# A two-layer crosscoder in one launch: recombination sums moved to accumulating transfers, the first and the last steps cut into pieces

### What is the reference?

```python
B, L, D, F = (512, 2, 1024, 4096)
f = relu(einsum('bld,ldf->bf', x, W_enc) + b_enc)
x_hat = einsum('bf,lfd->bld', f, W_dec) + b_dec
```

### What does the change do?

- After each dec2 and dec3 chunk VectorE makes two sums rather than seven (the PSUM banks 2 and 3); the five that read and write SBUF alone become accumulating transfers (`fold`) issued by GpSimd, in three dependent groups, and their consumers wait on `folded`. Signs move into `scale=-1.0` of ScalarE's copies and into later subtractions.
- The first pair of x and the first step's weights are loaded in pieces of 256 KB; the first product uses the first pieces alone, and the low parts of step 0 come ahead of the sums of step 1. The start has 12 rather than 8 warming matmuls.
- The last two steps run product by product (both steps' first, then their second), the last product after the first four of the last transposes, and the last sums wait for each product by itself.

```diff
...
     RAW = 4
-    WARM = 8
+    WARM = 12
     assert LAYERS == 2 and K == 2 * PAIRS * P and B == 512 and D == 2 * C and F == 8 * C
...
     COPIES = {"enc1": 3, "enc2": 0, "dec1": 3, "dec2": 2, "dec3": 2, "dec4": 0}
-    SUMS = {"enc1": 3, "enc2": 4, "dec1": 0, "dec2": 7, "dec3": 7, "dec4": 4}
+    SUMS = {"enc1": 3, "enc2": 4, "dec1": 0, "dec2": 2, "dec3": 2, "dec4": 4}
+
+    FOLDS = {"enc1": 0, "enc2": 0, "dec1": 0, "dec2": 5, "dec3": 5, "dec4": 0}
+    FOLDED = [16 * sum(FOLDS[ch[1]] for ch in CHUNKS[:n]) for n in range(len(CHUNKS) + 1)]
     COPIED = [sum(COPIES[ch[1]] for ch in CHUNKS[:n]) for n in range(len(CHUNKS) + 1)]
...
              "dec1": [(True, 1), (True, 2), (True, 3)],
-             "dec2": [(True, 1), (True, 2), (False, 1), (False, 3)],
-             "dec3": [(True, 1), (True, 2), (False, 1), (False, 3)]}
+             "dec2": [(True, 1), (True, 2), (False, 1), (False, 2)],
+             "dec3": [(True, 1), (True, 2), (False, 1), (False, 2)]}
     def dve_sums_of(s):
...
             if c == 0:
-                return 64, (T_PLACE if kind == "dec1" else 16), 20, 68
+                return 64, T_PLACE, 20, 68
             return 0, 8, 12, 4
-        U2, U3 = 24, 28
+        V_PLACE, U2, U3 = 16, 24, 28
         OUT_PLACE = 32
...
-            for s in range(RAW):
+
+            first_x, first_w = whole(X_PLACE[0]), slice(0, C)
+            sp.dma_start(first_x[:, 0, :], x_pairs[:, 0, 0, :]).then_inc(piece_loaded[0], 16)
+            sp.dma_start(w_pos(0, 0), w_enc[0:P, 0, first_w]).then_inc(piece_loaded[1], 16)
+            sp.dma_start(first_x[:, 1, :], x_pairs[:, 0, 1, :]).then_inc(x_loaded[0], 16)
+            sp.dma_start(w_pos(0, 1), w_enc[0:P, 1, first_w]).then_inc(piece_loaded[2], 16)
+            low = slice(PAIRS * P, (PAIRS + 1) * P)
+            sp.dma_start(w_pos(0, 3), w_enc[low, 1, first_w]).then_inc(w_loaded[0], 16)
+            sp.dma_start(w_pos(0, 2), w_enc[low, 0, first_w]).then_inc(w_loaded[0], 16)
+            for s in range(1, RAW):
                 load_x(s, X_PLACE[s], x_loaded[s])
...
+            def fold(dst, src):
+                pool.dma_start(whole(dst), whole(src), accum_op=ALU.add).then_inc(folded, 16)
+
+            for n, (_, kind, _, _, _) in enumerate(CHUNKS):
+                if not FOLDS[kind]:
+                    continue
+                y11, y12, y21, y22 = out_place(n)
+                pool.wait_ge(copied, COPIED[n + 1])
+                fold(y11, U2)
+                pool.wait_ge(summed, SUMMED[n + 1])
+                fold(U3, V_PLACE)
+                fold(y21, V_PLACE)
+                pool.wait_ge(folded, FOLDED[n] + 48)
+                fold(y12, U3)
+                fold(y22, U3)
+
...
                     act.wait_ge(summed, SUMMED[n])
+                    act.wait_ge(folded, FOLDED[n])
                 act.wait_ge(multiplied, BLOCKS[n * PAIRS + PAIRS - 1][0] - 2 + p + 1)
-                nc.scalar.copy(whole(dst), banks(p)).then_inc(copied, 1)
+                negative = kind != "enc1" and dst in (y22, U3)
+                nc.scalar.activation(whole(dst), banks(p), ACT.Copy,
+                                     scale=-1.0 if negative else 1.0).then_inc(copied, 1)
...
-            form_his(0, 0)
+            at, kh = pair_place(0, 0)
+            act.wait_ge(piece_loaded[0], 16)
+            nc.scalar.copy(forms[:, 0, 0, 0, :], place[:, at, :]).then_inc(begun_hi, 1)
+            act.wait_ge(piece_loaded[1], 16)
+            nc.scalar.copy(split(0, 0, 0)[:, 0:C], w_pos(0, 0)).then_inc(begun_hi, 1)
+            act.wait_ge(x_loaded[0], 16)
+            nc.scalar.copy(forms[:, 0, 0, 2, :], place[:, at + kh + 1, :]).then_inc(form_hi, 1)
+            act.wait_ge(form_summed, 1)
+            nc.scalar.copy(forms[:, 0, 0, 1:4:2, :], s_sum[:]).then_inc(form_hi, 1)
+            act.wait_ge(w_sums_done, 1)
+            nc.scalar.copy(split(0, 0, 0)[:, C:2 * C], w_pos(0, 1)).then_inc(hi_done, 1)
             for s in range(STEPS):
                 n, k = s // PAIRS, s % PAIRS
-                hi(s, 0)
+                if s:
+                    hi(s, 0)
                 if n and k == 1 and COPIES[CHUNKS[n - 1][1]] > 2:
...
                 elif kind in ("enc2", "dec4"):
-                    dve.wait_ge(multiplied, ready + (1 if k <= 2 else k - 1))
+                    if n < len(CHUNKS) - 1:
+                        dve.wait_ge(multiplied, ready + (1 if k <= 2 else k - 1))
+                    else:
+                        dve.wait_ge(multiplied, BLOCKS[STEPS - 3][1] + 2 * (1 if k <= 2 else k - 1))
+                    if kind == "dec4":
+                        dve.wait_ge(folded, FOLDED[n])
                     if k == 1:
                         op = add(y22, y12 if kind == "enc2" else y22, banks(0), sub)
+                    elif k == 2 and kind == "enc2":
+                        op = add(y21, y21, banks(0))
                     elif k == 2:
-                        op = add(y21, y21, banks(0))
+                        op = add(y21, banks(0), y21, sub)
                     elif k == 3:
...
                         dve.wait_ge(copied, COPIED[n])
+                        dve.wait_ge(folded, FOLDED[n])
                         dve.wait_ge(multiplied, ready + 3)
-                        op = add(y21, y22 if first else y21, banks(2))
-                    elif k == 2:
+                        op = add(y21, y22 if first else y21, banks(2), sub)
+                    else:
                         dve.wait_ge(copied, COPIED[n + 1])
-                        op = add(y11, y11, u2)
-                    elif k == 3:
                         dve.wait_ge(multiplied, ready + 4)
-                        op = add(u2, banks(3), u2, sub)
-                    elif k == 4:
-                        dve.wait_ge(summed, before + 3)
-                        op = add(u3, u2, u3, sub)
-                    elif k == 5:
-                        op = add(y21, y21, u2, sub)
-                    elif k == 6:
-                        dve.wait_ge(summed, before + 4)
-                        op = add(y12, u3, whole(out_place(n - 2)[1]) if first else y12)
-                    else:
-                        op = add(y22, u3, y22, sub if first else ALU.add)
+                        op = add(v, banks(3), u2, sub)
                 op.then_inc(summed, 1)
             nc.vector.memset(zeros[:], 0.0).then_inc(zeros_set, 1)
+            at, kh = pair_place(0, 0)
+            dve.wait_ge(begun_hi, 1)
+            add(forms[:, 0, 1, 0, :], place[:, at, :], forms[:, 0, 0, 0, :].bitcast(F32),
+                ALU.subtract).then_inc(begun_lo, 1)
+            dve.wait_ge(begun_hi, 2)
+            add(split(0, 0, 1)[:, 0:C], w_pos(0, 0), split(0, 0, 0)[:, 0:C].bitcast(F32),
+                ALU.subtract).then_inc(begun_lo, 1)
             form_sums(0, 0)
-            w_sums(0)
-            form_lo_direct(0, 0)
+            dve.wait_ge(piece_loaded[2], 16)
+            add(w_pos(0, 1), w_pos(0, 1), w_pos(0, 0)).then_inc(w_sums_done, 1)
+            dve.wait_ge(form_hi, 1)
+            add(forms[:, 0, 1, 2, :], place[:, at + kh + 1, :], forms[:, 0, 0, 2, :].bitcast(F32),
+                ALU.subtract)
             form_lo_sums(0, 0)
+            dve.wait_ge(hi_done, 1)
+            add(split(0, 0, 1)[:, C:2 * C], w_pos(0, 1), split(0, 0, 0)[:, C:2 * C].bitcast(F32),
+                ALU.subtract).then_inc(lo_done, 1)
+            dve.wait_ge(w_loaded[0], 32)
+            dve.wait_ge(w_sums_done, 1)
+            add(w_pos(0, 3), w_pos(0, 3), w_pos(0, 1)).then_inc(w_sums_done, 1)
+            dve.wait_ge(w_sums_done, 2)
+            add(w_pos(0, 2), w_pos(0, 2), w_pos(0, 3)).then_inc(w_sums_done, 1)
             for s in range(STEPS):
...
                     form_sums(r, i)
+                if s == 0:
+                    lo(s, 1)
                 if s + 1 < STEPS:
                     w_sums(s + 1)
-                lo(s, 0)
+                if s:
+                    lo(s, 0)
                 if k == 1 and kind in ("dec2", "dec3"):
                     take_out(n - 1, 2)
-                    take_out(n - 1, 3)
                 if k == 1 and kind == "enc1":
                     take_out(n - 1, 1)
-                lo(s, 1)
+                if s:
+                    lo(s, 1)
                 for r, i in FORMS_AT.get(s, ()):
...
                     take_out(n - 1, 3)
-                if k in (2, 3) and kind in ("dec2", "dec3"):
-                    take_out(n - 1, 2 * k)
-                    take_out(n - 1, 2 * k + 1)
             for m in range(1, 5):
...
         def _(pe):
-            def multiply(s):
+            def multiply(s, products):
                 n, k = s // PAIRS, s % PAIRS
                 r, kind, four, c, _ = CHUNKS[n]
-                if c == 0:
+                if c == 0 and s > 0:
                     pe.wait_ge(form_lo, form_counts(r, k))
-                for p in range(4 if four else 3):
+                for p in products:
                     q = p // 2
```

(25 more changed lines are left out.)

### What does the profiler show before the change?

How to read it: one execution, slowest core, us unless ns; L and a number is a source line. 1 busy time by engine, 2 the same in 40 slices (tenths; PEclk the granted TensorE clock), 3 DMA queues, 4 the chain that set the end, 5 groups by cost and what they waited for, 6 DMA issues and landing times.

```text
span 691.3 us, 7987 instructions
## 1 busy us (share of the span) xinstructions
PE 649.4 (94%) x2888; PEld 527.4 (76%) x2888; DVE 599.0 (87%) x773; ACT 339.2 (49%) x423; POOL 0.7 (0%) x6
## 2 busy tenths in 40 slices
PE   2989999999999999999999999998979998989996
PEld 0867888888878888888888888876757876767885
DVE  4999989879999858579994999999999999999844
ACT  3455335354564444556566665454444453454452
POOL 0000000000000000000000000000000000000000
PEclk9999999999999999999999999999999999999999
DMA  8966675665566564647455665654545554445524
GB/s 300 306 186 187 199 223 182 203 191 165 157 199 204 179 197 138 197 137 224 141 191 175 185 211 185 206 189 136 183 146 159 183 182 140 159 143 181 191 101 181
DMA packets 66518, 126.90 MB, mean 184 GB/s; under 512 B 4784, under 2 KB 4784, under 8 KB 66480
## 3 DMA queue, kind: packets, MB, share of 16 engines
q1 hardware_dynamic: 66480, 126.40, 56.9%
HBM read 122.18 MB, written 4.19 MB: 183 GB/s over the span
## 4 chain that ended last, share of the span: by engine, by line
PE 68%; DVE 25%; issue 4%; DMA 1%; ACT 1%; SPq 0%; DVEq 0%; ACTq 0%
PE sums L502 22%; PE sums L504 22%; PE sums L503 22%; DVE w_split L321 9%; DVE w_raw L321 5%; DVE place L321 5%; DVE forms L321 3%; PE sums L514 3%; DVE s_sum L321 3%; DMA w_raw<-w_enc 1%; ACT place L270 0%; ACT place L282 0%; ACT forms L250 0%; ACT w_split L232 0%; ACT forms L248 0%
## 5 line engine op out<-in xcount | busy, mean ns | idle before, releaser
L502 PE MATMUL sums<-w_split,forms 128*128 128x512 f32 x896 | 357.4, 399 | 34.8 <-DVE w_split L321 26.9
L232 ACT CAST w_split<-w_raw 128x1024 fp32r<-128x1024 f32 (+1 forms) x256 | 240.2, 945 | 297.1 <-PE sums L504 219.2
L504 PE MATMUL sums<-w_split,forms 128*128 128x512 f32 x896 | 352.0, 393 | 0.0
L503 PE MATMUL sums<-w_split,forms 128*128 128x512 f32 x896 | 351.8, 393 | 0.0
L321 DVE TENSOR_TENSOR w_split<-w_raw,w_split 128x1024 fp32r<-128x1024 f32 (+1 forms) x256 | 268.8, 1086 | 61.1 <-ACT w_split L232 61.0
L502 PEld LDWEIGHTS sums<-w_split,forms 128*128 128x128 f32 x896 | 169.8, 189 | 81.1 <-issue 29.6
L504 PEld LDWEIGHTS sums<-w_split,forms 128*128 128x128 f32 x896 | 169.8, 190 | 36.1
L503 PEld LDWEIGHTS sums<-w_split,forms 128*128 128x128 f32 x896 | 170.1, 190 | 33.5
L321 DVE TENSOR_TENSOR w_raw<-w_raw 128x512 f32<-128x512 f32 x256 | 176.2, 688 | 9.2 <-DMA w_raw<-w_enc 4.8
L321 DVE TENSOR_TENSOR place<-place,sums 128x1024 f32<-128x1024 f32 x28 | 32.5, 1214 | 8.1 <-PE sums L504 8.1
L321 DVE TENSOR_TENSOR place<-place 128x1024 f32<-128x1024 f32 x28 | 33.1, 1218 | 0.0
(11 more groups left out here) (16 smaller groups left out, 47.7 us busy)
## 6 DMA issues: line engine op xcount, KB each, us to landing
w_raw<-w_enc SPq DMA_DIRECT2D x96, 512.0 KB, 5.0
w_raw<-w_dec SPq DMA_DIRECT2D x96, 512.0 KB, 4.5
w_raw<-w_enc SPq DMA_DIRECT2D x32, 256.0 KB, 3.0
w_raw<-w_dec SPq DMA_DIRECT2D x32, 256.0 KB, 2.7
place<-xT SPq DMA_DIRECT2D x9, 512.0 KB, 7.6
outT<-place SPq DMA_DIRECT2D x16, 256.0 KB, 2.2
b_enc_sb<-b_enc SPq DMA_DIRECT2D x1, 16.0 KB, 8.8
b_dec_sb<-b_dec SPq DMA_DIRECT2D x1, 8.0 KB, 9.3
```

The costliest lines, as they stand in the source:

```text
L232: nc.scalar.copy(split(s, q, 0), w_pos(s, 2 * q, n)).then_inc(hi_done, 1)
L502: nc.tensor.matmul(out, v_hi, w_hi, start=k == 0, stop=False)
L503: nc.tensor.matmul(out, v_lo, w_hi, start=False, stop=False)
L504: last = nc.tensor.matmul(out, v_hi, w_lo, start=False, stop=k == PAIRS - 1)
```

### What were the times without the change?

| what | before |
|---|---|
| time, median of 3 (lowest to highest) | 693.49 us (693.22 to 693.76) |
| profiled execution, its own time | 693.06 us |
| its span | 691.3 us |
| TensorE matmul busy | 649.4 us (94%) |
| VectorE busy | 599.0 us (87%) |
| ScalarE busy | 339.2 us (49%) |
| chain that ended last | PE 68%, DVE 25%, issue 4% |
| last product on the chain ends, then three VectorE sums | at 679.0 us, 3.49 us |
| then 32 transposes, then the last bias addition | 3.73 us, 0.75 us |

### What happened to the run time?

The edit saved 3.0% of the run time.

The kernel after the change takes 672.82 us (median of 4, 672.02 to 673.54) beside 693.38 us before: a ratio of 0.9697, with a 95% interval from 0.9678 to 0.9716. It is faster by 20.6 us. The spans of the two profiled executions, 691.3 and 670.2 us, differ by 21.1 us.

A forecast was written before the change was run, and what follows sets the result against it. VectorE was taken to set the pace where the change acts. From 693.5 us, less 13 (middle) and 3 (start), plus 0.4 (end) and 0.5 (folds), it forecast about 678 us, range 672 to 687.

The forecast's parts named there:

- the moved sums: Middle, after the four dec2 and dec3 chunks: five of seven sums leave VectorE, 24 us in all; a gain of 13 us.
- visible idle time of 18.7 us: TensorE's idle time in two stretches between 410 and 670 us, with VectorE 98% busy; not all of it comes back.
- about 5 us of idle time: Middle: TensorE idle time estimated to be left, as form steps still stall behind VectorE.
- The start: Kernel start: first product near 6 us, not 17.5 us; only VectorE's saved idle counts, about 3 us gained.
- The end: Last two steps: last product, its sum and 16 transposes still follow each other; nothing gained, perhaps 0.4 us lost.
- The transfers: The folds, 20 accumulating transfers of 512 KB on engines about half busy: expected hidden, about 0.5 us in all.
- the rival: Accumulating takes several times a plain load's 5.0 us, delaying weight loads and sums: about 702 us; chance of slower 0.12.

### Why was the prediction right, and where a step of it was off?

**The main cause.** VectorE, 97 to 98% busy, set the pace of the chunks in which it also made the recombination sums of a dec2 or dec3 chunk, and the change took twenty of these sums, 1.22 us each, off it. With these sums alone given back to VectorE, and all the rest of the change kept, the kernel took 692.3 us; without them there it takes 672.8 us, beside 693.4 us before. With the transfers alone, and the old start and end, it took 673.5 us. The prediction named this cause, and forecast 678 us in a range from 672 to 687 us; the time lies at the low edge, because the gain of the moved sums was put too low.

The length of one such sum is no surprise: the Trainium skill, "VectorE: DVE Perf Modes", section "The TRN2 errata — SBUF-src ops pay a fixed extra latency per instruction", has (N + 151) / 0.96 ns for a float32 addition of two tensors, by which I estimate 1224 ns for 1024 elements; the trace agrees, with 1218 ns.

**The step that was mis-sized: the moved sums, forecast at 13 us, measured at 19.9 us.** The 19.9 us already have the transfers' cost of 0.8 us in them, which the prediction booked apart. The prediction took TensorE's visible idle time of 18.7 us as all that could come back, left 5 us of it in place, and gave the gain the rest. The idle part was about right: in the four stretches of the trace that begin with those sums, one after each dec2 and dec3 chunk, idle time fell by 14.5 us (18.6 to 4.1). But the busy time of the same matmuls fell too, by 5.4 us (200.8 to 195.4), and the prediction had no term for that. Two things make a wait cost more than the idle time beside it. First, a wait could be followed by matmuls at about half rate: before, eight of them start 0.43 us apart after a wait of 3.74 us, and eight more after one of 2.28 us; after the change none do in these stretches. By their starts each group cost about 1.6 us, 3.2 us together. Second, a matmul's record lasts 0.39 us in a stream that starts one each 0.23 us, so 0.16 us of each wait counts as busy, and the second matmul after a wait starts 0.31 us behind the first or later, which is another 0.08 us. The four stretches have 14 waits before and 6 after; eight fewer at 0.24 us are 1.9 us by my estimate. That leaves 0.3 us of the 5.4 us unexplained.

A better sum would have gone by VectorE: a chunk that it paces becomes shorter by about what it is spared, until TensorE's own pace stops that. Two sums fewer (2.44 us) shortened the three four-product chunks that follow such sums by 2.24 to 2.30 us; five fewer (6.09 us) by 5.00 to 5.70 us, down to 44.1 us in two of them, where TensorE is 99% busy. The three-product chunks that follow the second dec3 chunk gained nothing by two sums and 4.0 us by five, as the two came after the wait that counted there.

**What remains.** The prediction left about 5 us of idle time, in the steps that also make forms; 4.1 us remain, but elsewhere, so this number came near by luck. In the four stretches TensorE's waits for low parts fell from 11.0 to 0.2 us, and 3.9 us are waits for a sum out of a PSUM bank. The largest, 2.63 us, is for VectorE's second sum after the second dec2 chunk, which stands behind three weight sums and a low part. That the second sum rather than the third now frees the fourth product's banks shows no gain of its own: with the five sums back on VectorE this order was kept, and the total was 1.0 us better than before, no more than the new start gained less what the new end lost.

**The start, forecast at 3 us.** The first product begins at 5.8 us and not at 17.5 us, as forecast (near 6), and this is worth only 1.8 to 2.7 us, for the reason that the prediction gave: the first chunk goes at VectorE's pace, and TensorE waits 1.80, 2.61 and 4.91 us for low parts before the second step begins. The size was slightly too high.

**The end, forecast as a loss of up to 0.4 us; it lost 0.8 us.** The chain of the kernel after, its last pieces in order of time (start, duration, what):

```profile
658.44 1.92 PE sums L580 x16
660.36 0.24 PE sums L568
...
661.80 1.23 DVE place L368
...
663.08 1.98 PE sums L580 x16
...
665.08 0.75 DVE place L532
```

The first 16 transposes no longer wait, but the last product (1.4 us), its sum (1.23 us) and 16 transposes follow each other behind them. From the transposes of the last chunk's sixth step to the end of the last transposes it takes 15.4 us and took 14.8 us (665.06 - 649.67, 686.37 - 671.60). The other 0.2 us lie behind the last addition, in the stores.

**The transfers, forecast at 0.5 us, with the rival that they take several times a plain load and make the kernel slower.** They take 7.8 us at the median beside 4.9 us for a plain transfer of the same size, not several times that. With them left out the kernel took 671.7 us, not clearly less than 672.8 us; two four-product chunks are equally long with and without them at 44.1 us. Only the last stretch, of three-product chunks, pays: 0.8 us, where VectorE waits 3.7 us for weights, and 1.7 us in the kernel with the transfers alone. The cost was put slightly too low, and the rival did not come about. The Trainium skill, "DMA: Bandwidth & Descriptors", section "SWDGE vs HWDGE vs iDMA", says that GpSimd's and SyncE's transfers use different queues within each DMA engine, which takes them in turn. The trace has the transfers in a queue of their own, and the decoder's weight loads of 512 KB land after 4.9 us with them and 4.5 us without; that the engines take the queues in turn no run here shows.

### What carries over to other kernels?

Where a helper engine is 97% busy and the matmuls wait for it, size a saving by the helper's own time, chunk by chunk, down to the matmuls' pace, and not by the matmul engine's visible idle time, which here fell 5 us less than the cost did. Ask too whether the work that is moved stands ahead of the wait. Sums that touch SBUF alone, and whose readers come a chunk later, went here to accumulating transfers on DMA engines that were half busy, for 0.8 to 1.7 us; the late loads were in the stretch with the shortest steps. An earlier first matmul, here by 11.7 us, brought only about 2 us, as VectorE paced what followed.

### What did the runs show of the hardware?

A wait of nearly the same length may or may not be followed by a lower clock. In the same place, after the second dec2 chunk, 2.63 us in the kernel after the change and 2.60 us in the one with the transfers alone were not; 2.60 us without the transfers and 2.60 us with two sums moved were; and so was 2.28 us in a later chunk before the change. These windows, first of the kernel before (its start, after the wait of 3.74 us, after the wait of 2.28 us), show it (granted clock ahead of the last two columns):

```profile
17.40:23.20 5.80, 5.71 (x14) 4.50 (x15) 5.59 (x9) 2.17 (x4) 0.00 (x0) 1.00 1.06 373
514.50:518.20 3.70, 3.59 (x9) 2.86 (x10) 3.60 (x7) 0.88 (x1) 0.00 (x0) 0.57 0.36 91
...
624.22:627.86 3.64, 3.64 (x10) 2.87 (x9) 3.64 (x4) 0.76 (x1) 0.00 (x0) 0.53 0.73 214
```

then of the kernel with the transfers left out:

```profile
505.00:509.00 4.00, 3.55 (x9) 2.80 (x10) 3.90 (x7) 0.56 (x1) 0.00 (x0) 0.57 0.31 83
```

of that with two sums moved:

```profile
508.97:512.72 3.75, 3.75 (x10) 2.94 (x11) 3.68 (x6) 0.95 (x1) 0.00 (x0) 0.54 0.10 17
```

and of that with the transfers alone:

```profile
507.11:510.87 3.76, 3.76 (x17) 3.11 (x17) 3.66 (x6) 2.00 (x3) 1.75 (x2) 1.00 0.62 108
```

What decides between the two cases stays open. A granted clock of 0.53 to 0.57 over a window that also has some full-rate matmuls is the lower level, 1.2 GHz, for most of it. The column doesn't always show it: from 17.4 to 23.2 us it reads 1.00, while matmuls start 0.43 us apart as at the lower level. The starts are the safer sign. The Trainium skill, "TensorE: Matmul & The Clock Gate", section "Wait — 56ns, not 53.3ns?", has 426.7 ns from start to start at 1.2 GHz and 215.7 ns at 2.4 GHz for 512 columns. The first agrees with the 0.43 us here; at the higher level the trace has 0.23 us, and here that decides.
